# Two-layer expert transformer: routed sums added into x by accumulating transfers in the second layer's first layernorm

**Profile.** One profiled execution on the slowest core, in us unless ns is written; L12 is line 12 of the kernel. 1 busy time (PEld: TensorE's weight loads), 2 busy tenths in 40 slices (PEclk: granted clock), 3 DMA queues, 4 the chain that ended last, 5 costly groups with the idle time before them and its releaser, 6 DMA issues. The chain is left out here.

```text
span 1702.9 us, 18485 instructions
## 1 busy us (share of the span) xinstructions
PE 1358.9 (80%) x5753; PEld 805.8 (47%) x5753; DVE 522.1 (31%) x1354; ACT 406.8 (24%) x691; POOL 662.8 (39%) x621
## 2 busy tenths in 40 slices
PE   0138999599999999962899897888398998999895
PEld 0016676254554545522455676665144454444452
DVE  7885773011111111107101665465011111111110
ACT  3532321011111111103443111331022232222221
POOL 0560577233333333325310432167134444444442
PEclk9968999799999999985899998899699999999998
DMA  9106410299999999937130002741745554444442
GB/s 369 62 0 232 165 63 1 87 338 367 367 386 364 380 359 375 373 101 296 43 111 0 13 1 77 316 77 44 185 72 86 90 91 90 79 88 88 91 59 39
DMA packets 91386, 273.52 MB, mean 161 GB/s; under 512 B 27020, under 2 KB 29836, under 8 KB 77728
## 3 DMA queue, kind: packets, MB, share of 16 engines
q1 hardware_dynamic: 60592, 217.89, 34.7%
q0 software_dynamic: 30720, 54.69, 17.2%
HBM read 224.16 MB, written 52.89 MB: 163 GB/s over the span
## 5 line engine op out<-in xcount | busy, mean ns | idle before, releaser
L1630 POOL DMA_INDIRECT out<-x_res,e_entries x80 | 126.0, 1575 | 257.8 <-DMA out<-x_res,e_entries 179.0
L1667 PE MATMUL bank<-e_gate_up,x_res 128*128 x640 | 223.4, 493 | 0.8 <-ACT x_res L1713 0.8
L1687 PE MATMUL bank<-e_down,x_res 96*128 x320 | 154.3, 605 | 17.2 <-DMA e_down<-in_down 16.6
L1449 PE MATMUL bank<-e_gate_up,e_xT 128*64 128x352 f32 x1024 | 159.8, 464 | 0.7 <-ACT e_xT L1491 0.7
L1404 POOL DMA_INDIRECT total<-e_y,e_targets x64 | 91.9, 1435 | 172.6 <-ACT e_y L1500 158.7
L503 PE MATMUL bank<-r_xnT,s_gate_up 128*128 128x256 f32 (+2 forms) x640 | 149.5, 392 | 3.9 <-DVE x_res L535 3.9
L1667 PEld LDWEIGHTS bank<-e_gate_up,x_res 128*128 128x128 f32 x640 | 116.8, 193 | 66.6 <-issue 4.2
L503 PEld LDWEIGHTS bank<-r_xnT,s_gate_up 128*128 128x128 f32 (+2 forms) x640 | 113.6, 180 | 35.6 <-issue 8.7
L512 PE MATMUL bank<-s_down,s_hT 128*128 128x512 f32 (+2 forms) x256 | 122.0, 618 | 10.2 <-DVE s_hT L530 10.2
L628 POOL DMA_INDIRECT list<-r_entries,r_slots x96 | 94.6, 986 | 82.1 <-DVE r_entries L851 53.7
L1449 PEld LDWEIGHTS bank<-e_gate_up,e_xT 128*64 128x64 f32 x1024 | 80.0, 138 | 83.0 <-issue 59.4
(11 more groups left out here) (272 smaller groups left out, 1900.8 us busy)
## 6 DMA issues: line engine op xcount, KB each, us to landing
e_gate_up<-in_gate_up SPq DMA_DIRECT2D x64, 1408.0 KB, 9.6
e_down<-in_down SPq DMA_DIRECT2D x32, 1024.0 KB, 13.0
e_down_rest<-in_down_rest SPq DMA_DIRECT2D x32, 384.0 KB, 14.8
e_gate_up<-in_gate_up SPq DMA_DIRECT2D x16, 768.0 KB, 17.3
total<-xa_zeros SPq DMA_DIRECT2D x32, 256.0 KB, 4.1
rows<-r_normed SPq DMA_DIRECT2D x32, 256.0 KB, 3.9
e_down<-in_down SPq DMA_DIRECT2D x16, 384.0 KB, 15.0
x_res<-in_x SPq DMA_DIRECT2D x4, 1024.0 KB, 9.0
```

Of the source, the lines that this page charges most:

```text
L1449: last = nc.tensor.matmul(bank[half][r, 0:W], xT[:, k, r], gate_up[:, i, e, k, half * W:(half + 1) * W], start=(k == 0), stop=(k == KC - 1))
L1630: nc.gpsimd.indirect_dma_start(out=total, out_offset=bass.IndirectOffsetOnAxis(ap=entries[:, j, 0:1], axis=0), in_=y[j % 2], in_offset=Non ...
L1667: last = nc.tensor.matmul(bank[j % 2][:, 0:2 * W], xT[j % 2][:, k, :], gate_up[:, bass.ds(e * (KC * 2 * W) + k * 2 * W, 2 * W)], start=(k ...
L1687: last = nc.tensor.matmul(bank[6 + j % 2][:], hT[0:w, c, :], down[:, bass.ds(e * (NP * D) + c * D, D)], start=(c == 0), stop=(c == NP - 1))
```

**Starting point.**

| | before |
|---|---|
| time, median of 3 runs | 1718.54 us (1711.82 to 1723.26) |
| the profiled execution: time, span | 1704.7 us, 1702.9 us |
| TensorE busy (matmul) | 1358.9 us, 80% |
| VectorE busy | 522.1 us, 31% |
| ScalarE busy | 406.8 us, 24% |
| GpSimd busy | 662.8 us, 39% |
| DMA, mean over the span | 161 GB/s |
| mean granted TensorE clock | 0.932 of full speed |

**Computes.**

```python
def _layernorm(x, axis=-1, eps=1e-05):
    m = jnp.mean(x, axis=axis, keepdims=True)
    v = jnp.var(x, axis=axis, keepdims=True)
    return (x - m) / jnp.sqrt(v + eps)

x = x + _L0_xattn_ref(_layernorm(x, axis=-1), ctx_2048, mask_Bx1xS2_ff0)
x = x + _L0_ffn_ref(_layernorm(x, axis=-1), L0_ffn_gate_w, ...)      # 64 routed experts, 6 per token, and a shared one
x = x + _L1_xattn_ref(_layernorm(x, axis=-1), ctx_2048, ctx_2048, L1_xattn_Wh, ...)   # retention, 4 heads
x = x + _L1_ffn_ref(_layernorm(x, axis=-1), L1_ffn_router_w, ...)    # 16 routed experts, 4 per token, and a shared one
```

**Patch.** The two loads of each batch, GpSimd's sum, VectorE's sum and the buffer for the first table are gone. GpSimd issues, for each batch and table, one transfer of 1 MB that adds rows of the table to x in SBUF: first the four of the first table, then, as each of these has landed, the one of the second table for the same batch. VectorE waits for a batch's second transfer and takes the statistics. The queue of SyncE holds only the preload. Everything from the statistics on is as before.

```diff
--- before.py
+++ after.py
@@ -358,12 +358,11 @@
                 multiply(NT - 1)
 
 
-def layernorm(pg, name, routed, spare, preload):
+def layernorm(pg, name, routed, preload):
 
     nc, x, bank = pg.nc, pg.x, pg.bank
     with ExitStack() as ctx:
         xh = pg.sb(ctx, name + "_normed", [P, 4, D])
-        y = pg.sb(ctx, name + "_routed", [P, 2, TB, D])
         stats = pg.sb(ctx, name + "_stats", [P, TB, 6])
         mv = pg.sb(ctx, name + "_mv", [P, NT, 2])
         var = pg.sb(ctx, name + "_var", [P, NT])
@@ -373,7 +372,6 @@
         shift = pg.sb(ctx, name + "_shift", [P, NT])
         dve = pg.sem(name + "_dve")
         fetched = [[pg.sem(f"{name}_fetched{b}_{e}") for e in range(2)] for b in range(B)]
-        first_summed, summed = pg.sem(name + "_first_summed"), pg.sem(name + "_summed")
         var_ready = pg.sem(name + "_var_ready")
         sd_ready = pg.sem(name + "_sd_ready")
         normed = pg.sem(name + "_normed")
@@ -384,23 +382,24 @@
         with nc.Block() as block:
             @block.gpsimd
             def _(pool):
-                for n in range(NT):
-                    b = n // TB
+                def accumulate(b, e):
+                    nc.gpsimd.dma_start(x[:, TB * b:TB * b + TB, :],
+                                        routed[e][b * S:(b + 1) * S, :].rearrange("(n p) d -> p n d", p=P),
+                                        accum_op=ALU.add).then_inc(fetched[b][e], 16)
+
+                for b in range(B):
+                    accumulate(b, 0)
+                for b in range(B):
                     pool.wait_ge(fetched[b][0], 16)
-                    nc.gpsimd.tensor_tensor(x[:, n, :], x[:, n, :], y[:, b % 2, n % TB, :], ALU.add
-                                            ).then_inc(first_summed, 1)
+                    accumulate(b, 1)
 
             @block.vector
             def _(v):
                 link = Chain(v, dve)
                 for b in range(B):
                     four = slice(TB * b, TB * b + TB)
+                    v.wait_ge(fetched[b][1], 16)
                     for n in range(TB):
-                        v.wait_ge(fetched[b][1], 16)
-                        v.wait_ge(first_summed, TB * b + n + 1)
-                        nc.vector.tensor_tensor(x[:, TB * b + n, :], x[:, TB * b + n, :], spare[:, TB * b + n, :], ALU.add
-                                                ).then_inc(summed, 1)
-                        v.wait_ge(summed, TB * b + n + 1)
                         last = nc.vector.bn_stats(stats[:, n, :], x[:, TB * b + n, :])
                     link(last)
                     for n in range(TB):
@@ -449,12 +448,6 @@
 
             @block.sync
             def _(sp):
-                for b in range(B):
-                    if b >= 2:
-                        sp.wait_ge(summed, TB * (b - 1))
-                    for e, to in enumerate((y[:, b % 2], spare[:, TB * b:TB * b + TB, :])):
-                        sp.dma_start(to, routed[e][b * S:(b + 1) * S, :].rearrange("(n p) d -> p n d", p=P)
-                                     ).then_inc(fetched[b][e], 16)
                 preload(sp)
 
 
@@ -1792,8 +1785,7 @@
     with ExitStack() as outer:
         with ExitStack() as ctx:
             heads = Retention(pg, outer, ctx)
-            layernorm(pg, "ln1", routed=[pg.dram[f"total0_{e}"] for e in range(2)], spare=heads.o,
-                      preload=heads.preload)
+            layernorm(pg, "ln1", routed=[pg.dram[f"total0_{e}"] for e in range(2)], preload=heads.preload)
             retention_heads(pg, ctx, heads)
         with ExitStack() as ctx:
             retention_out(pg, ctx, heads)
```

**After the run.** Slower: a run takes 1.0% more time than it did.

| | before | after |
|---|---|---|
| time, median of 4 runs each | 1720.22 us (1711.82 to 1723.26) | 1736.7 us (1730.3 to 1740.85) |
| ratio | | 1.0102, 95% interval 1.0068 to 1.0136 |
| the profiled execution: time, span | 1704.7 us, 1702.9 us | 1730.3 us, 1728.5 us |
| VectorE busy | 522.1 us | 504.7 us |
| GpSimd busy | 662.8 us | 649.7 us |

The kernel became slower by 1.0%, 17.5 us by the ratio (0.0102 x 1720.22; the interval is 11.7 to 23.4 us). VectorE and GpSimd did less, as the change intends, and 8.39 MB moved from one DMA queue to the other. (In the page before, the slice that holds most of the stage, 766 to 809 us, has 2 for TensorE and 7 for VectorE: TensorE is at its lowest there since the kernel's start, but VectorE was as busy or busier in the first slices.)

What follows compares the result with a forecast made beforehand. The second layer's first layernorm was taken to become DMA-bound: accumulations 38 us, preload 10, issue 2, so the last batch lands at 818 us; about 10.5 us more work makes the next stage 10 us later: 1728 us, range 1712 to 1747.

Steps and rivals of the forecast that it cites:

- the stage is short, serial and on the path: Second layer's first layernorm: a short serial stage costs 51 us, only 8 of them DMA latency, and nothing afterwards recovers time.
- VectorE's time for a batch falls: In the layernorm, removing sums of about 0.9 us each cuts VectorE's batch time from about 9.3 to about 5.5 us.
- The rate of the adding transfers: Eight accumulations in the layernorm, 4096 packets of 2 KB at an estimated 150 ns over 16 engines, take 38 us.
- The preload, 10 us at full rate: The heads' 4.3 MB preload, no longer held back, shares the DMA engines from the start: another 10 us at 411 GB/s.
- Issue, taken at 2 us: Issuing the layernorm's accumulating transfers adds 2 us before the last batch lands at 818 us.
- The step that failed: Layernorm's end: last batch lands at 818 us, about 10.5 us more work follows, next stage starts at about 828.5.
- The way to the other side: Accumulating packets cost 106 ns like plain ones: last batch lands at 807 us, kernel ends at 1716 us; no separate chance.

**Why the prediction was right in direction and range, and too small in size.**

Forecast was a loss of 10 us, 1728 us with 1712 to 1747 as the range; measured were 1736.7 us, a loss of 17.5 us. Of the chances, "within 1%" had 0.66 and "slower by over 1%" 0.31; the ratio of 1.0102, with an interval from 1.0068 to 1.0136, lies on the border and decides for neither. The main cause, shown by the experiments: the change puts more DMA time into a stage that waits for DMA. The layernorm stands alone between two stages that keep TensorE busy, and in it every byte of DMA ahead of the first batch is waited for by all engines. The change adds to it in two ways. Transfers that add into x run at about half the rate: 5.05 us per MB where the same transfers as plain copies took 2.72. And 4.3 MB of preload, the next stage's data, are now issued first. The stage grew from 51.0 to 69.8 us, by 18.9 us, which agrees with the loss of the kernel.

One ladder of kernels leads from the kernel before to the one after. With the sums left out, plain copies by GpSimd, the two tables' transfers interleaved and the preload last, the stage took 42.1 us: taking the sums off the engines, and with them the waits of the loads for free buffers, is worth 8.9 us. Making the transfers adding ones brings it to 57.5 (+15.4), putting the preload first to 67.1 (+9.6), and the order of the change, the first table of all batches ahead of any second, to 69.8 (+2.8). What a step is worth depends a little on where it is taken: in the order of the change, with the preload first, plain copies in place of adding ones gave 12.6 us and not 15.4, and the preload held back alone gave 9.7.

- That the stage is short, serial and on the path, and that nothing behind it gives the time back: right. The kernel's 17.5 us and the stage's 18.9 agree, and with the preload held back the kernel was 9.0 us and the stage 9.1 us above before. With order and preload both mended it fits less well: stage +6.5, kernel +0.9 (interval to +5.5), and the reason is open.
- That VectorE's time for a batch falls, from 9.3 to about 5.5 us, and is not what counts: right. It waits 59.2 us for the first batch, takes each batch's statistics in 2.47 us, and has the first batch ready for ScalarE 4.7 us after it began. The sums that went away were taken at about 0.9 us each; GpSimd's took 1.3 to 1.6 us.
- The rate of the adding transfers, estimated as 150 ns of an engine per 2 KB row between 106 (plain loads) and 193 (a mix of small indirect transfers): measured 5.05 us x 16 / 512 = 158 ns, 40.4 us for eight instead of 38. Near, and partly by luck: neither figure between which it was chosen is this transfer. The 106 ns mix the table loads, 2 KB packets at 85 to 94 ns, with the preload's larger packets. What sets an adding transfer apart is that a plain packet of GpSimd's queue carries 3.8 KB in about the time in which an adding one carries 2.0.
- The preload, 10 us at full rate: held back, it gave 9.7 us, and put first in the kernel before it cost 11.1. Right.
- Issue, taken at 2 us: too little. With the preload held back the first adding transfer landed 9.9 us after the block's start, 4.8 us more than its own 5.05. Together with the 2.4 us by which the eight transfers took longer than reckoned, this put the last landing at 822.7 and not at 818 us.
- The step that failed: the stage's end was reckoned as the last batch's landing, 818 us, plus one batch's tail of 10.5 us, the work from its statistics to the next stage. That takes the last landing for the bound. But landings come 5.05 us apart, and a batch takes 6.4 us on ScalarE, whose root for the next batch stands behind the copies of this one (root at 817.19 us for a batch that had landed at 812.6). So the bound is the first batch, at 807.5 us, and all four batches follow it, 29.8 us to the first matmul at 837.25. Of the 8.8 us missed, 4.7 lie in the landing (822.7 for 818) and about 4 in the tail (14.5 for 10.5): the last batch stood in ScalarE's line.
- The way to the other side, that adding transfers cost what plain ones do and the kernel ends level: as plain copies in the same order, the stage still took 57.2 us, 6.2 more than before. Even at the plain rate this arrangement would have lost in the stage, for the preload and the order stay.

**What to carry to other kernels.**

An accumulating transfer saves engine time and pays with DMA time, here 5.05 instead of 2.72 us per MB; in a stage where the engines already wait for data that is a loss (57.5 us for the stage in the best arrangement tried, 51.0 before). Whether it pays under a stage in which DMA is idle was not tried here. When loads are moved from one queue to another, look at what stood behind them in the old one: here the preload lost its brake and went first, for about half of the loss (9.7 of 18.9 us). And in a pipeline of a few batches, ask first when the first batch is ready and how long one batch takes on the slowest engine; the last landing is the bound only if the landings are further apart than that.

**What the runs showed of the hardware that was not expected.**

- Transfers of 1 MB from HBM into SBUF by GpSimd's queue: plain 388 to 390 GB/s in packets of 3.8 KB, adding 205 to 207 GB/s in packets of 2.0 KB, at nearly the same busy time per packet (162 and 173 ns). The Trainium skill (DMA: Bandwidth & Descriptors, section "Bandwidth") gives 341 GB/s for 1 MB of plain load from this queue; a stream of them was faster here. The same row gives 6.15 us, which for 1 MB would be 170 GB/s; measured in the stream were 2.72 us. Plain loads of the same tables by SyncE's queue ran in packets of 2 KB (878 packets and 1.77 MB from 768 to 774 us in the kernel before), at 0.856 x 16 x 6 us / 878 = 94 ns each, start included, so 2 KB is not slow by itself in that queue.
- GpSimd is mostly busy for 1.28 to 1.36 us to issue an adding transfer of 1 MB and for 0.75 us to issue a plain one. In the kernel after, three other transfers were queued each time GpSimd issued one, so that this did not delay a batch.
- While both queues had work (769 to 787 us in the kernel after), the preload moved 4.19 MB in 711 packets and the adding transfers 1.20 MB in 602. The packets were nearly even in number, so the larger ones of the preload (5.9 KB in the mean) took most of the rate, and the adding stream moved at 67 GB/s, a third of its 205 afterwards.
- In the kernel before, VectorE was slower while GpSimd was summing. Its variance step for a batch took 1.19 us and ended with GpSimd's last sum (794.0 us), against 0.17 us for the last batch, when GpSimd had no sum left:

```profile
787.71 6.26 POOL L390 TENSOR_TENSOR x_res<-x_res,ln_routed 128x512 f32<-128x512 f32 x4 [3.05 <-DMA ln_routed<-total]
792.81 1.19 DVE L409 TENSOR_SCALAR ln_var<-ln_mv 128x4 f32<-128x4 f32 x1
...
810.69 0.17 DVE L409 TENSOR_SCALAR ln_var<-ln_mv 128x4 f32<-128x4 f32 x1
```

  Its sums took 1.02 to 1.04 us beside GpSimd's (the first of all 1.52) and 0.67 to 0.69 without. A batch took 9.3 us beside them and the last one 7.6, so part of what the change gives back on VectorE is this waiting, and not the sums themselves.
